# One core, attention and FP4 FFN: output projection on split fp32r operands, and a shared last inner chunk in the FFN's down projection

## The chip, the cores and the metric

The program runs on one core of one Trainium2 chip. Its time is device time in microseconds (us). Instructions run on TensorE (PE, with its weight loads as PEld), VectorE (DVE), ScalarE (ACT), GpSimd (POOL), and the sync engine's DMA queue (SP). Lower is better.

## The reference, cut to what matters

8 sequences of 1024 tokens with 256 features, 16 heads of 16. The FFN has 704 inner columns, and every operand of its products goes through a blockwise FP4 quantise and dequantise.

```python
qkv = tokens @ qkv_w.T + qkv_b                       # (8, 1024, 768)
q, k = rotate(q), rotate(k)                          # rotary, then divided by their norms
attn = softmax(einsum('bhqd,bhkd->bhqk', q, k) * 0.25)
out  = einsum('bhqk,bhkd->bhqd', attn, v)            # (8, 1024, 256)
x = layernorm(x + out @ out_w.T + out_b)
h = silu(fp4(x) @ fp4(w_gate).T) * (fp4(x) @ fp4(w_up).T)   # 704 inner columns
x = layernorm(x + fp4(h) @ fp4(w_down).T)
```

## The kernel before

The 8192 tokens are 64 tiles of 128. One software pipeline runs over steps `u` (81 of them, `STEPS`), and every engine has its own hand-written order of work within a step; nothing is scheduled by a planner. In a full step PE does, for one (sequence, group of 4 heads, half of the queries), the scores and the product with the values in 8 blocks, and between these blocks the projections of other tiles: q, k and v of tile `u`, the attention projection of tile `u - 13` (`C1`), gate and up of tile `u - 15` (`C2`), transposes of the gated row and the down projection of tile `u - 16` (`C3`). Attention starts at `u = 8` (`ATTN`), and the steps after `u = 63` have no new tile to project.

fp32 products are made in one of two ways. `project_parts` (L391) takes both operands split in a high and a low fp32r part and issues three matmuls per 128-deep chunk: hi*hi, lo*hi, hi*lo. `attention_projection` (L454) uses plain fp32 operands `onT` and `wout`, two matmuls in the program, which the trace shows as four PE instructions. The high part is written by ACT from PSUM, the low part by DVE (PSUM minus the high part).

The places that the steps of the prediction name:

- DVE `divide` (L788 to L792) makes `onT = oraw * osum` near the end of a step, from what SP's DMAs brought (L336, L339). `attention_projection` uses it one step later.
- DVE `hqT_parts(t, 1)` (L866) writes the low part of the two last inner chunks of the down projection. `qk_projection` (L472) must wait for it, since the bank `BA` that it writes holds the transposed rows until then. The 704 inner columns fill five chunks and half of a sixth; the rest of the sixth is zero (memsets at L718).
- POOL runs, in order: `low_parts` (L229, two instructions, after ACT's `qk_high`, L584), two small pairs for the layer norms (L1026, L1030), `bias_x` (L1019), then in the next step `rotate_cosine` (L238), `inverse_norms` (L1009, and the slow L1012), `rotate` (L245).
- DVE `normalise` (L777) needs L1012 and L245; ACT's `qk_high` needs L777; POOL's `low_parts` needs `qk_high`.
- SP waits for the first of the two `low_parts` instructions, then issues two transposes (L281, L285), four loads for `divide` (L336, L339) and the load of `xb` (L343), one behind the other.

## Time and profile before

| | us |
|---|---|
| median of 3 runs | 1645.15 (1644.76 to 1645.36) |
| the profiled execution | 1644.34 |
| its span | 1642.6 |

| engine | busy us | share |
|---|---|---|
| PE | 1509.6 | 92% |
| ACT | 1322.7 | 81% |
| DVE | 1199.4 | 73% |
| POOL | 884.9 | 54% |

Busy time is a sum over a whole run with four stretches: a head up to about 88 us without attention, a ramp up to about 305 us in which the FFN's weights are quantised and the FFN starts, 47 full steps of 22.8 us up to about 1374 us, then 8 steps without new tiles, and from about 1530 us a tail without attention. A busy PE is not PE at its peak, because the ends of matmuls are modelled; the distance between the starts of two instructions tells more than their durations. PE's granted clock is 1.00 from 300 to 1500 us and 0.86 in the last stretch.

### The profile page before, as it was taken

To read this page: it belongs to the slowest core of one execution; us is meant where nothing else is said; L and a number is where in the kernel's file an instruction comes from. 1 tells how busy PE (TensorE), PEld (TensorE's weight loads), DVE (VectorE), ACT (ScalarE), POOL (GpSimd) and SP (SyncE) were. 2 spreads that over 40 slices of the span, in tenths; PEclk is the share of its full clock that TensorE was granted. 3 is DMA by queue.
4 is the path that set the end of the run, shared out by engine and by line. 5 is a ranking of instruction groups with operands and counts; after the bars stand their busy time and mean duration, and the time that the engine had idled before them with its cause. 6 is when DMAs were issued, how large, how long until landed. Compare 5 with 4: busy or idle time off the path is not lost.

```text
span 1642.6 us, 30116 instructions
## 1 busy us (share of the span) xinstructions
PE 1509.6 (92%) x10402; PEld 810.8 (49%) x10402; DVE 1199.4 (73%) x2778; ACT 1322.7 (81%) x1758; POOL 884.9 (54%) x679
## 2 busy tenths in 40 slices
PE   3477789999999999999999999999999999999765
PEld 2322224555555555555555555555555555555665
DVE  4565467777777777777777777877778777666886
ACT  1178879988899888998889998898988899999321
POOL 5645546666566665666656666666665664111210
PEclk9989989999999999999999999999999999999887
DMA  3312232222222222222222222222222221111100
GB/s 99 67 43 59 62 69 63 56 65 69 66 72 56 63 69 65 73 60 59 69 66 72 55 63 69 66 72 61 58 69 66 72 58 54 40 40 39 52 23 13
DMA packets 235239, 99.22 MB, mean 60 GB/s; under 512 B 158544, under 2 KB 226256, under 8 KB 235088
## 3 DMA queue, kind: packets, MB, share of 16 engines
q1 hardware_dynamic: 234656, 96.45, 22.8%
q8 instruction: 83, 1.36, 0.4%
q10 hardware_dynamic: 432, 0.85, 0.2%
q14 instruction: 68, 0.56, 0.1%
HBM read 38.01 MB, written 25.69 MB: 39 GB/s over the span
## 4 chain that ended last, share of the span: by engine, by line
PE 81%; DVE 6%; ACT 6%; issue 4%; DMA 1%; SPq 1%; POOL 0%; DVEq 0%; POOLq 0%; ACTq 0%
PE bank L395 34%; PE pv L387 25%; PE scores L372 15%; ACT prob L558 4%; PE bank L401 4%; PE bank L462 3%; DMA osum<-inverse_sums 1%; ACT qk L584 1%; DVE qk L229 1%; DVE h_v L706 1%; DVE h_am L697 1%; DVE h_v L711 0%; DMA prob<-in_qkv_wT 0%; DVE h_v L709 0%; ACT h_e L606 0%
## 5 line engine op out<-in xcount | busy, mean ns | idle before, releaser
L558 ACT ACTIVATE prob<-scores 128x1024 f32<-128x1024 f32 x1024 | 994.7, 1029 | 91.9 <-PE scores L372 90.5
L387 PE MATMUL pv<-prob,vbuf 128*32 128x512 f32 x4096 | 500.1, 606 | 0.0
L1012 POOL TENSOR_TENSOR rnorm<-ssqc,mhalf 128x32 f32<-128x32 f32 x64 | 363.8, 5684 | 5.4
L372 PE MATMUL scores<-qT,kT 64*128 64x512 f16 x2048 | 328.9, 385 | 38.1 <-ACT prob L558 36.4
L1026 POOL TENSOR_TENSOR ve<-mv,epsb 128x1 f32<-128x1 f32 x128 | 68.4, 534 | 439.1 <-DVE mv L810 374.9
L372 PEld LDWEIGHTS scores<-qT,kT 64*128 64x128 f16 x2048 | 80.3, 93 | 346.7 <-ACT prob L558 258.0
L387 PEld LDWEIGHTS pv<-prob,vbuf 128*32 128x32 f32 x4096 | 107.8, 110 | 260.1 <-issue 259.9
L229 POOL TENSOR_TENSOR qk<-rot_c,qk 128x512 f16<-128x512 f32 x112 | 131.6, 1197 | 178.1 <-ACT qk L584 178.1
L395 PE MATMUL bank<-wgu_hi,xqT_hi 128*128 128x352 f32 x512 | 193.1, 377 | 18.4 <-DVE xqT_lo L832 18.4
L395 PE MATMUL bank<-wgu_hi,xqT_lo 128*128 128x352 f32 x512 | 168.8, 330 | 0.0
L395 PE MATMUL bank<-wgu_lo,xqT_hi 128*128 128x352 f32 x512 | 168.0, 328 | 0.0
L840 DVE SCALAR_TENSOR_TENSOR h<-h,bank 128x352 f32<-128x352 f32 x128 | 66.7, 521 | 121.4 <-ACT h L599 120.9
L395 PE MATMUL bank<-wqkv_hi,xT_hi 128*128 128x512 f32 (+1 forms) x256 | 100.6, 393 | 51.1 <-DVE vbuf L751 31.8
L395 PE MATMUL bank<-wdn_hi,hqT_hi 128*128 128x256 f32 x384 | 127.2, 331 | 12.4 <-DVE hqT_lo L866 7.5
L395 PEld LDWEIGHTS bank<-wgu_hi,xqT_hi 128*128 128x128 f32 x512 | 99.5, 194 | 59.8 <-issue 40.2
L395 PE MATMUL bank<-wdn_hi,hqT_lo 128*128 128x256 f32 x384 | 108.9, 284 | 0.0
L395 PE MATMUL bank<-wdn_lo,hqT_hi 128*128 128x256 f32 x384 | 108.7, 283 | 0.0
L606 ACT ACTIVATE h_e<-h_v 128x704 bf16<-128x704 f32 (+1 forms) x77 | 57.0, 740 | 58.4 <-DVE h_v L706 58.4
L395 PEld LDWEIGHTS bank<-wgu_hi,xqT_lo 128*128 128x128 f32 x512 | 100.2, 196 | 0.0
L395 PEld LDWEIGHTS bank<-wgu_lo,xqT_hi 128*128 128x128 f32 x512 | 99.3, 194 | 0.0
L599 ACT ACTIVATE h<-bank 128x352 f32<-128x352 f32 x128 | 61.6, 481 | 44.9 <-PE bank L395 44.9
L395 PEld LDWEIGHTS bank<-wdn_hi,hqT_hi 128*128 128x128 f32 x384 | 73.1, 190 | 48.9 <-issue 38.7
(84 smaller groups left out, 2673.9 us busy)
## 6 DMA issues: line engine op xcount, KB each, us to landing
attn_outT<-osb SPq DMA_DIRECT2D x64, 256.0 KB, 2.0
xT_s<-in_xT SPq DMA_DIRECT2D x64, 128.0 KB, 2.2
oraw<-attn_outT SPq DMA_DIRECT2D x128, 64.0 KB
osum<-inverse_sums SPq DMA_DIRECT2D x128, 64.0 KB
xb<-in_x SPq DMA_DIRECT2D x64, 128.0 KB, 2.5
out<-y SPq DMA_DIRECT2D x64, 128.0 KB, 1.9
h<-in_gate_up_w SPq DMA_DIRECT2D x11, 128.0 KB, 2.1
kT<-qk SPq DMA_TRANSPOSE x64, 3.2
```

The costliest lines, as they stand in the source:

```text
L229: eng.tensor_tensor(dst, qkn[:, heads, :][:, :, None, :].broadcast_to([P, H, 2, HD]), high_slots(t)[:, which, :, :, :], ALU.subtract).then ...
L372: last = pe.matmul(scores[:, p, ab, :], kT[rows, k_pair + p, j * P:(j + 1) * P], qT[rows, q_pair + p, :], start=True, stop=True, tile_posi ...
L387: last = pe.matmul(pv[r:r + 2 * HD, :], values, prob[:, (a * KB + j) % 3, hh, :], start=j == 0, stop=j == KB - 1, tile_position=(0, r))
L395: last = pe.matmul(out_, lhsT[l][:, c, :], rhs[w][:, c, cols], start=(c, l, w) == (0, 0, 0), stop=(c, l, w) == (of - 1, 0, 1))
L401: last = pe.transpose(out_[:, k * P:(k + 1) * P], src[:, c * P:(c + 1) * P], ident[:])
L462: last = pe.matmul(BB[:, 0:D], onT[:, c, :], wout[:, c, :], start=c == 0, stop=c == DC - 1)
L558: act.activation(prob[:, (a * KB + j) % 3, 2 * p:2 * p + 2, :], scores[:, p, :, :], ACT.Exp, scale=SM_SCALE).then_inc(S["act_exp"], 1)
L599: act.activation(h[:, t % 2, i * HALF:(i + 1) * HALF], BB[:, 0:HALF], ACT.Tanh, scale=0.5)\
L606: act.activation(e, v, ACT.Abs, scale=STEP_SCALE).then_inc(S[name], 1)
L840: dve.scalar_tensor_tensor(row, row, 1.0, BB[:, 0:HALF], ALU.add, ALU.mult)\
L1012: pool.tensor_tensor(rnorm[:, t % 2, :], ssqc[:], mhalf[:].broadcast_to([P, 2 * H]), ALU.pow)\
L1026: pool.tensor_tensor(ve[:], mv[:, 1:2], epsb[:], ALU.add).then_inc(S[name], 1)
```

## The change

The attention projection uses `project_parts` with `onT_hi`, `onT_lo`, `wout_hi`, `wout_lo`: six fp32r matmuls per tile in the place of two fp32 ones. `divide` writes its product back into `oraw`; POOL makes `onT_hi` from it (`attention_high`), and DVE makes `onT_lo` in the next step (`attention_low`). `wout` is loaded into `y2` and split by two DVE instructions at `u = 8`.

The last 64 inner columns of a row are copied behind themselves (POOL's `repeat_columns` for the gated rows, DVE for the two row blocks of `down_w`), so that after the transposes the sixth chunk has them twice. In `hqT_hi` the lower 64 partitions keep the high part and the upper 64 are overwritten with the low part; `wdn_hi` has the high part twice and `wdn_lo` is zero in its upper half. The sixth chunk then needs two matmuls, not three. DVE's L866 becomes two instructions.

```diff
     IC = -(-I // P)
+    HP = I - (IC - 1) * P
+    assert 2 * HP == P
     HALF = I // 2
...
         wqkv_hi, wqkv_lo = sb("wqkv_hi", [P, DC, 3 * D], F32R), sb("wqkv_lo", [P, DC, 3 * D], F32R)
-        wout = sb("wout", [P, DC, D])
+        wout_hi, wout_lo = sb("wout_hi", [P, DC, D], F32R), sb("wout_lo", [P, DC, D], F32R)
         wgu_hi = sb("wgu_hi", [P, DC, 2 * I], F32R)
...
         osum = sb("osum", [P, DC, P])
-        onT = sb("onT", [P, DC, P])
+        onT_hi, onT_lo = sb("onT_hi", [P, DC, P], F32R), sb("onT_lo", [P, DC, P], F32R)
         x1 = sb("x1", [P, 4, D])
...
         h = sb("h", [P, 2, IC * P])
-        hqT_hi, hqT_lo = sb("hqT_hi", [P, IC, P], F32R), sb("hqT_lo", [P, IC, P], F32R)
+        hqT_hi, hqT_lo = sb("hqT_hi", [P, IC, P], F32R), sb("hqT_lo", [P, IC - 1, P], F32R)
         y2 = sb("y2", [P, 2, D])
...
             "vec_norm": ["norm"],
-            "vec_sums": ["recip"], "vec_c0": ["onT"],
+            "vec_sums": ["recip"], "vec_c0": ["onT", "lo"], "pool_c0": ["hi"], "vec_wo": ["hi", "lo"], "pool_hc": ["copy"], "vec_wc": ["copy"],
             "vec_c1": ["y", "stats", "aggr"],
...
             "vec_gate": ["s0", "h0", "s1", "h1"],
-            "vec_hq": QUANT, "vec_hT": ["a", "b"],
+            "vec_hq": QUANT, "vec_hT": ["a", "c", "b"],
             "vec_c4": ["y", "stats", "aggr", "out"],
-            "vec_w": QUANT, "vec_wg": ["lo"], "vec_wd": ["a", "b"],
+            "vec_w": QUANT, "vec_wg": ["lo"], "vec_wd": ["a", "c", "b"],
             "rot_c": ["rot_c"], "rot": ["rot"], "lo": ["lo_k", "lo_q"],
...
                 rows = down_w[w * P:(w + 1) * P, :] if w < DC else gate_up_w[(w - DC) * P:(w - DC + 1) * P, :]
+                if w == 0:
+                    sp.wait_ge(su_vec, 2)
                 sp.dma_start(h[:, w % 2, 0:weight_shape(w)[0]], rows).then_inc(d_w[w % 2], 16)
...
             sp.dma_start(sinb[:], rope_sin.rearrange("p (t d) -> p t d", t=KB)).then_inc(d_table, 16)
-            for dst, src in ((ident[:], identity), (wout[:], out_wT.rearrange("(c p) n -> p c n", p=P)),
+            for dst, src in ((ident[:], identity), (y2[:], out_wT.rearrange("(c p) n -> p c n", p=P)),
                              (outb[:], out_b.partition_broadcast(P))):
...
                 if t is not None:
-                    wait(sp, "vec_c0", "onT", t - 1)
+                    wait(sp, "vec_c0", "lo", t - 1)
                     if t % QT == 0:
...
                 for c in chunks:
-                    for l, w in ((0, 0), (1, 0), (0, 1)):
+                    for l, w in ((0, 0), (0, 1)) if c == IC - 1 else ((0, 0), (1, 0), (0, 1)):
                         last = pe.matmul(out_, lhsT[l][:, c, :], rhs[w][:, c, cols], start=(c, l, w) == (0, 0, 0),
...
                 else:
+                    wait(pe, "pool_hc", "copy", t)
                     wait(pe, "vec_hT", "a", t)
...
                     return
-                wait(pe, "vec_c0", "onT", t)
+                wait(pe, "vec_c0", "lo", t)
                 wait(pe, "vec_gate", "s1", t - 2)
...
                     wait(pe, "vec_wd", "b", DC - 1)
-                for c in range(DC):
-                    last = pe.matmul(BB[:, 0:D], onT[:, c, :], wout[:, c, :], start=c == 0, stop=c == DC - 1)
-                last.then_inc(S["pe_c1"], 1)
+                    wait(pe, "vec_wo", "lo", 0)
+                project_parts(BB[:, 0:D], (onT_hi, onT_lo), (wout_hi, wout_lo), slice(0, D), range(DC), DC)\
+                    .then_inc(S["pe_c1"], 1)
 
...
                     transposes(BB, h[:, w % 2, :], range(4)).then_inc(S["pe_wd"], 1)
+                    wait(pe, "vec_wc", "copy", w)
                     transposes(BC, h[:, w % 2, :], range(4, IC)).then_inc(S["pe_wd"], 1)
...
 
-            for i in range(2):
-                dve.memset(h[:, i, I:IC * P], 0.0).then_inc(su_vec, 1)
+            dve.memset(h[HP:P, 0, 0:D], 0.0).then_inc(su_vec, 1)
+            dve.wait_ge(su_vec, 1)
+            dve.tensor_copy(wdn_lo[HP:P, IC - 1, :], h[HP:P, 0, 0:D]).then_inc(su_vec, 1)
             dve.wait_ge(d_wqkv, 16 * DC)
...
                 dve.wait_ge(d_oraw, 16 * N_ORAW * (t + 1))
+                dve.tensor_tensor(oraw[:], oraw[:], osum[:], ALU.mult).then_inc(S["vec_c0"], 1)
+
+            def attention_low(t):
+                if t is None:
+                    return
+                wait(dve, "pool_c0", "hi", t)
                 wait(dve, "pe_c1", "attn_out", t - 1)
-                dve.tensor_tensor(onT[:], oraw[:], osum[:], ALU.mult).then_inc(S["vec_c0"], 1)
+                dve.tensor_tensor(onT_lo[:], oraw[:], onT_hi[:], ALU.subtract).then_inc(S["vec_c0"], 1)
 
...
                     wait(dve, "act_hT", "b", t)
-                    dve.tensor_tensor(hqT_lo[:, 4:IC, :], second_half(BA), hqT_hi[:, 4:IC, :], ALU.subtract)\
+                    rows = second_half(BA)
+                    dve.tensor_tensor(hqT_lo[:, 4, :], rows[:, 0, :], hqT_hi[:, 4, :], ALU.subtract)\
+                       .then_inc(S["vec_hT"], 1)
+                    dve.tensor_tensor(hqT_hi[HP:P, 5, :], rows[HP:P, 1, :], hqT_hi[HP:P, 5, :], ALU.subtract)\
                        .then_inc(S["vec_hT"], 1)
...
                          lambda: wait(dve, "act_we", "e", w), lambda: None, *part)
+                if 7 in part and w < DC:
+                    wait(dve, "vec_w", "out", w)
+                    dve.tensor_copy(h[:, w % 2, I:IC * P], h[:, w % 2, I - HP:I]).then_inc(S["vec_wc"], 1)
 
...
                     wait(dve, "act_wd", "b", w)
-                    dve.tensor_tensor(wdn_lo[:, 4:IC, columns], second_half(BC), wdn_hi[:, 4:IC, columns],
+                    rows = second_half(BC)
+                    dve.tensor_tensor(wdn_lo[:, 4, columns], rows[:, 0, :], wdn_hi[:, 4, columns], ALU.subtract)\
+                       .then_inc(S["vec_wd"], 1)
+                    dve.tensor_tensor(wdn_lo[0:HP, 5, columns], rows[0:HP, 1, :], wdn_hi[0:HP, 5, columns],
                                       ALU.subtract).then_inc(S["vec_wd"], 1)
...
                     continue
+                if u == ATTN:
+                    dve.wait_ge(d_late, 16 * N_LATE)
+                    dve.tensor_copy(wout_hi[:], y2[:]).then_inc(S["vec_wo"], 1)
+                    wait(dve, "vec_wo", "hi", 0)
+                    dve.tensor_tensor(wout_lo[:], y2[:], wout_hi[:], ALU.subtract).then_inc(S["vec_wo"], 1)
                 a, t0, t1, tq = item(u, ATTN + 1), item(u, C0), item(u, C1), item(u, CQ)
...
                 first_norm(tq)
+                attention_low(t1)
                 if u > ATTN:
...
 
+            def attention_high(t):
+                if t is None:
+                    return
+                wait(pool, "vec_c0", "onT", t)
+                wait(pool, "pe_c1", "attn_out", t - 1)
+                pool.tensor_copy(onT_hi[:], oraw[:]).then_inc(S["pool_c0"], 1)
+
+            def repeat_columns(t):
+                if t is None:
+                    return
+                wait(pool, "vec_hq", "out", t)
+                pool.tensor_copy(h[:, t % 2, I:IC * P], h[:, t % 2, I - HP:I]).then_inc(S["pool_hc"], 1)
+
             def bias_x(t):
...
                     continue
+                repeat_columns(item(u, C3))
                 if u > ATTN and tb is not None:
...
                 bias_x(tx)
+                attention_high(item(u, C0))
 
```

POOL before, in the middle of the run, from the second pair of a layer norm to `rotate` of the next step:

```order
L1026 TENSOR_TENSOR ve<-mv,epsb 128x1
L1030 TENSOR_TENSOR rs<-ve,mhalf 128x1
L1019 TENSOR_TENSOR xb<-xb,outb 128x256
L238 TENSOR_TENSOR rot_c<-qk,cosb 128x512
L1009 TENSOR_SCALAR ssqc<-ssq 128x32
L1012 TENSOR_TENSOR rnorm<-ssqc,mhalf 128x32
L245 TENSOR_TENSOR rot_c<-rot_c,rot_s 128x512
```

The same place after the change:

```order
L1067 TENSOR_TENSOR ve<-mv,epsb 128x1
L1071 TENSOR_TENSOR rs<-ve,mhalf 128x1
L1060 TENSOR_TENSOR xb<-xb,outb 128x256
L1048 CAST onT_hi<-oraw 128x256
L1054 COPY h<-h 128x64
L240 TENSOR_TENSOR rot_c<-qk,cosb 128x512
L1037 TENSOR_SCALAR ssqc<-ssq 128x32
L1040 TENSOR_TENSOR rnorm<-ssqc,mhalf 128x32
L247 TENSOR_TENSOR rot_c<-rot_c,rot_s 128x512
```

Two instructions stand between `bias_x` (xb) and `rotate_cosine` (rot_c from qk), ahead of everything that leads to `rotate`.

DVE before, from `divide` into the next step, in the middle of the run:

```order
L792 TENSOR_TENSOR onT<-oraw,osum 128x256
L714 TENSOR_TENSOR h<-h_v,h_sc 128x704
L832 TENSOR_TENSOR xqT_lo<-bank,xqT_hi 128x256
L770 TENSOR_REDUCE ssq<-rot_s 128x32
L817 TENSOR_SCALAR x<-x,mv,rs 128x256
L762 TENSOR_TENSOR rot_s<-qk,sinb 128x512
L697 TENSOR_REDUCE x_am<-x 128x16
```

The same place after the change:

```order
L798 TENSOR_TENSOR oraw<-oraw,osum 128x256
L720 TENSOR_TENSOR h<-h_v,h_sc 128x704
L845 TENSOR_TENSOR xqT_lo<-bank,xqT_hi 128x256
L777 TENSOR_REDUCE ssq<-rot_s 128x32
L830 TENSOR_SCALAR x<-x,mv,rs 128x256
L805 TENSOR_TENSOR onT_lo<-oraw,onT_hi 128x256
L769 TENSOR_TENSOR rot_s<-qk,sinb 128x512
L703 TENSOR_REDUCE x_am<-x 128x16
```

`divide` writes `oraw`, and the low part of the attention rows (onT_lo) stands between the layer norm (x) and `rotate_sine` (rot_s).

PE before, at the attention projection of a full step, behind the first chunk of the down projection:

```order
L395 MATMUL bank<-wdn_lo,hqT_hi 128x256
L462 MATMUL bank<-wout,onT 128x256 x2
L395 MATMUL bank<-wqkv_hi,xT_hi 128x512
L395 MATMUL bank<-wqkv_hi,xT_lo 128x512
L395 MATMUL bank<-wqkv_lo,xT_hi 128x512
```

The same place after the change:

```order
L399 MATMUL bank<-wdn_lo,hqT_hi 128x256
L399 MATMUL bank<-wout_hi,onT_hi 128x256
L399 MATMUL bank<-wout_hi,onT_lo 128x256
L399 MATMUL bank<-wout_lo,onT_hi 128x256
L399 MATMUL bank<-wout_hi,onT_hi 128x256
L399 MATMUL bank<-wout_hi,onT_lo 128x256
L399 MATMUL bank<-wout_lo,onT_hi 128x256
L399 MATMUL bank<-wqkv_hi,xT_hi 128x512
```

The fp32 pair is replaced by six fp32r matmuls of the same width, still ahead of the q and k projection.

## Rows read from the trace of the kernel before

**Rows 1.** The page: busy time of the engines, and the chain that ended last.
```profile
PE 1509.6 (92%) x10402; PEld 810.8 (49%) x10402; DVE 1199.4 (73%) x2778; ACT 1322.7 (81%) x1758; POOL 884.9 (54%) x679
...
PE 81%; DVE 6%; ACT 6%; issue 4%; DMA 1%; SPq 1%; POOL 0%; DVEq 0%; POOLq 0%; ACTq 0%
```

**Rows 2.** Timeline, PE: start, duration, instruction, count; around two attention projections.
```profile
805.07 0.28 PE L395 MATMUL bank<-wdn_lo,hqT_hi 128*128 128x256 f32 x1
805.19 1.03 PE L462 MATMUL bank<-wout,onT 128*128 128x256 f32 x4
806.24 0.47 PE L395 MATMUL bank<-wqkv_hi,xT_hi 128*128 128x512 f32 x1
806.54 0.40 PE L395 MATMUL bank<-wqkv_hi,xT_lo 128*128 128x512 f32 x1
...
964.64 1.02 PE L462 MATMUL bank<-wout,onT 128*128 128x256 f32 x4
965.32 0.58 PE L395 MATMUL bank<-wqkv_hi,xT_hi 128*128 128x512 f32 x1
965.74 0.39 PE L395 MATMUL bank<-wqkv_hi,xT_lo 128*128 128x512 f32 x1
```

**Rows 3.** Timeline, DVE, full steps; in brackets idle time before it and its releaser.
```profile
799.12 0.55 DVE L732 TENSOR_TENSOR xT_lo<-xT_s,xT_hi 128x256 fp32r<-128x256 f32 x1 [1.30 <-ACT xT_hi L566]
...
800.39 0.68 DVE L777 TENSOR_TENSOR rot_c<-rot_c,rnorm 128x512 f32<-128x512 f32 x1
801.61 0.52 DVE L840 SCALAR_TENSOR_TENSOR h<-h,bank 128x352 f32<-128x352 f32 x1 [0.54 <-ACT h L599]
...
803.81 1.39 DVE L714 TENSOR_TENSOR x_v<-x_v,x_sc 128x256 f32<-128x256 f32 x1
...
805.67 0.42 DVE L866 TENSOR_TENSOR hqT_lo<-bank,hqT_hi 128x256 fp32r<-128x256 f32 x1
...
811.68 0.88 DVE L714 TENSOR_TENSOR h<-h_v,h_sc 128x704 f32<-128x704 f32 x1
...
814.89 0.70 DVE L762 TENSOR_TENSOR rot_s<-qk,sinb 128x512 f32<-128x512 f32 x1
...
963.19 0.41 DVE L714 TENSOR_TENSOR x_v<-x_v,x_sc 128x256 f32<-128x256 f32 x1
```

**Rows 4.** Timeline, POOL, the same stretch.
```profile
798.11 1.27 POOL L245 TENSOR_TENSOR rot_c<-rot_c,rot_s 128x512 f32<-128x512 f32 x1
802.60 2.32 POOL L229 TENSOR_TENSOR qk<-rot_c,qk 128x512 f16<-128x512 f32 x2 [3.22 <-ACT qk L584]
...
811.73 1.44 POOL L1019 TENSOR_TENSOR xb<-xb,outb 128x256 f32<-128x256 f32 x1
813.12 1.28 POOL L238 TENSOR_TENSOR rot_c<-qk,cosb 128x512 f32<-128x512 f32 x1
814.75 0.38 POOL L1009 TENSOR_SCALAR ssqc<-ssq 128x32 f32<-128x32 f32 x1 [0.34 <-DVE ssq L770]
815.21 5.69 POOL L1012 TENSOR_TENSOR rnorm<-ssqc,mhalf 128x32 f32<-128x32 f32 x1
```

**Rows 5.** Timeline of ACT and of SP's queue, the same stretch.
```profile
801.44 1.09 ACT L584 ACTIVATE qk<-rot_c 128x1024 f16<-128x1024 f32 x1
...
803.85 1.28 SPq L281 DMA_TRANSPOSE kT<-qk  x1
```

**Rows 6.** POOL's L1019 over the whole run: ns min/median/max, first and last start.
```profile
L1019 POOL TENSOR_TENSOR xb<-xb,outb x64: 728/1213/1488, 196.9 to 1586.1; 128x256 f32<-128x256 f32 x64
```

**Rows 7.** Groups by line, shapes apart: busy us, mean ns, idle before.
```profile
L1001 POOL MEMSET vbuf<- 128x4592 f32 x1 | 3.9, 3925 | 0.3 <-POOLq L1085 0.3
...
L792 DVE TENSOR_TENSOR onT<-oraw,osum 128x256 f32<-128x256 f32 x64 | 27.2, 425 | 41.8 <-DMA osum<-inverse_sums 41.5
```

**Rows 8.** The chain in order of time, at the first attention step.
```profile
86.12 0.69 DVE rot_c L777
```

**Rows 9.** Timeline, PE, in the tail.
```profile
1550.88 0.38 PE L395 MATMUL bank<-wdn_hi,hqT_hi 128*128 128x256 f32 x1 [0.81 <-DVE hqT_lo L866]
```

## The prediction

> **What bounds the kernel now.** The page comes first. PE is busy 92% of the span, and the chain that ended last runs over PE for 81% [rows 1]. Read alone, that says that each PE microsecond saved is a microsecond won. Both figures rest on modelled ends of matmuls, so the next view is PE's timeline around the attention projection, read by the distance from start to start [rows 2]. In step 805 the four fp32 instructions start at 805.19, the q and k projection at 806.24, and its second matmul at 806.54: 1.35 us in all. In step 964 the same work takes 965.74 - 964.64 = 1.10. The difference is a wait. DVE's L866, the low part for which the q and k projection waits, ends in step 805 at 805.67 + 0.42 = 806.09, just ahead of 806.24 [rows 2, 3]. Step 805 is the usual one, step 964 the rare one. So in nearly every full step PE stands for about 0.25 us behind DVE at this place, and the page calls it busy.
>
> Next, why DVE is late. Two places before L866 stands L714 on x_v. It takes 1.39 us in step 805 and 0.41 in step 963 for one shape [rows 3]. POOL's pair L229 runs meanwhile, from 802.60 to 804.92 [rows 4], and L714 ends at 805.20, 0.28 after it. A DVE instruction that reads two SBUF operands waits here until POOL's instruction is over. It goes the other way too: POOL's L1019 started at 811.73 and took 1.44, while DVE's L714 on h ran from 811.68 to 812.56 [rows 3, 4]; alone it takes 0.73, its least [rows 6].
>
> The Trainium skill, SBUF — State Buffer, section "SBUF: two separate sides", calls the pair of ports that DVE and GpSimd share an exclusive lock held for a whole instruction, taken by DVE operations with two SBUF inputs when GpSimd reads SBUF. By that rule, the trace agrees (1.39 against 0.41 us).
>
> Last, the loop that closes over a step. ACT's qk_high (801.44) starts POOL's low_parts (802.60); SP issues its first transpose at 803.85, when the first half of that pair is done, and then loads for divide and for xb one by one [rows 4, 5]; divide waits for them, 41.5 us over the run [rows 7]; DVE's L714 on h and POOL's L1019 follow (811.68, 811.73), then L238 (813.12), L1009 (814.75), L1012 (815.21, 5.69 us), L245, then on DVE L732, two more and L777, then ACT again [rows 3, 4]. No PE work is in this loop. Its free time is small. L1009 waited 0.34 for DVE. L777 ends at 801.07 and ACT starts at 801.44, of which about 0.35 is free. L732 is tied to L245: it ends at 799.67, 0.29 after L245's end at 799.38. So this loop has about 0.7 us to spare.
>
> **The change part by part,** against the profiled execution's own 1644.34 us (the median is 0.81 above it).
>
> PE, attention projection. Six fp32r matmuls, 0.12 from start to start (805.07 to 805.19, 256 columns) [rows 2], are 0.72; with 0.23 for the first matmul of 512 columns (965.74 to the next, estimated as twice 0.12) it is 0.95 where 1.35 stood. The gain is 0.40 if the DVE wait falls away too, and 0.15 if only the streaming counts. If L866 still gates, it is nothing.
>
> PE, last inner chunk: one matmul less, 0.12 per step. It lies just ahead of the next scores, on PE's path. PE in all: 0.12 to 0.52 per step, over 47 full steps 6 to 24 us, if PE set the step.
>
> DVE, L866 in two: from 512 columns in about 0.69 (L762's 0.70) [rows 3] and 256 in 0.42, 256 columns more cost 0.28, so 128 columns cost 0.28 each; instructions overlap by 0.08, so the pair ends at 0.20 + 0.28 = 0.48, 0.06 later than before. PE is gated 0.06 later.
>
> POOL, two copies more between L1019 and L238. No row shows a copy on POOL. Bounds: two-operand additions take 0.73 at 256 columns and 1.27 at 512 [rows 4, 6], thus 2.1 ns per column and 0.19 fixed. A memset of 4592 columns takes 3.93 [rows 7], 0.86 ns per column. With one source, 256 + 64 columns cost at least 0.27 and two times 0.19: 0.65. At the two-operand price they cost 0.73 + 0.32 = 1.05. I take 0.70, near the lower end, because a copy moves one operand as the memset does. A gain is excluded: nothing leaves POOL.
>
> The Trainium skill, GPSIMD Engine Reference, section 3.1, gives 1.03 cycles per element for light one-input bodies and 2.6 for tensor_tensor. At 1.2 GHz this would make the two copies an estimated 0.27 us plus dispatch, the lower end; no run here shows it yet.
>
> DVE, onT_lo, ahead of rotate_sine (L762). It has two SBUF operands, 256 columns, 0.33 after overlap. L238 would end at 814.40 + 0.70 = 815.10; onT_lo is ready at 814.89 and must wait like L714, so it ends at 815.10 + 0.28 = 815.38, and L762 0.61 later, with a squeezed-in L1009 near 816.05 where it ended at 815.59. L1012 reads SBUF and could only start in earnest after L762, so it, and L245, come 0.45 later. 0.35 of that is free. The loop gets longer by 0.10 us per step, to about 22.87: 47 x 0.10 = 4.7 us. PE, with 0.12 to 0.52 less, then waits for ACT through the scores, and its gain is not collected.
>
> Waits added elsewhere: PE's waits for the POOL copy and for onT_lo are for work that ends 8 us or more earlier; SP's wait for onT_lo (in the place of onT) stands behind its transposes, for work done early in the step before. They cost nothing.
>
> Head: two DVE instructions over 512 columns at u = 8 stand ahead of L777, which lies on the chain at 86.12 [rows 8]. At 0.4 to 0.7 each, 1.1. The weights' copies and split instructions add some 0.4. In the four steps from u = 12 on, POOL's queue already runs without a pause, and the onT_hi copy (0.41) adds up to 1.6; I take 1.5. Sum +3.0. The memsets and the copy at the start lie under the first loads.
>
> After 1374 us no new tiles come, and the loop above is gone. The dropped matmul gives 8 x 0.12 = 0.9 less; PE waits for ACT behind the attention projection. Tail: PE waits for L866 (0.81 us at 1550.88) [rows 9], on a serial chain of DVE, where the split costs its 0.20: 8 x 0.20 = +1.6, less 0.2 at the end: +1.4.
>
> Sum: 4.7 + 3.0 - 0.9 + 1.4 = +8.2; 1644.3 + 8.2 = 1652.5, **taken as 1652**.
>
> **The rivals.** *A, PE sets the step.* The chain [rows 1] speaks for it, the gap at L866 and the loop without PE against it. If the later qk_high lets DVE's L714 win against POOL's second L229 (as in step 963: L866 comes early and PE is free), and POOL's copies find room, the step shrinks by 0.52: -24 + 3.5 = 1623. Half of it, 0.2 per step, gives 1637.
> *B, the copies are cheap and find room.* At 0.50 together the loop has its old length, L866 gates 0.06 later and the dropped matmul gives 0.12 back: 47 x -0.06 = -3, with +3.5 elsewhere: 1645. It decides below 0.60 us for the pair.
> *C, slower by much.* Copies at 1.05 or more, or a fp32 to fp32r cast that costs as much as an addition of two operands, with a hold by DVE of up to 0.76 (1488 - 728 ns) [rows 6]. The loop takes every 0.1 us above 0.60: at 1.05, 0.45 per step, +21 + 3.5 = 1669. With a hold in half of the steps 1685.
> *D, the change adds as much PE time as it takes*: six matmuls might not pack at 0.12. They have the form of those at 805.07, so this gets 2%, inside B.
>
> **How the numbers follow.** The forecast (loop longer by 0.05 to 0.25 us per step, 1648.5 to 1660) has 0.42. B (1642 to 1648.5) has 0.24, A 0.20, C 0.14. The range leaves out half of A (full PE gain) and the dear half of C: 1635 to 1667. What this measurement can tell from no change is about 0.2%, 3.3 us. Slower by more: forecast and C, 0.55. Within: most of B, 0.22. Faster: A and the rest of B, 0.23.
>
> **What would show it.** Right: L245 starts later against low_parts of its step, L732 is held longer, ACT's L584 follows L777 within 0.05 us, the PE records show the attention projection in six starts 0.12 apart, and the full step measures 22.8 to 23.0. The q and k projection's gap behind L866 may fall away without a gain. Wrong: a full step below 22.7 with L238 later all the same would mean that the loop has more room than 0.7 us, or that PE is in it. POOL rows for onT_hi above 0.6 us would mean C.

## The result, and the profile after

| | before | after |
|---|---|---|
| median, us | 1644.53 (1642.78 to 1647.19, 20 runs) | 1652.14 (1644.93 to 1658.01, 20 runs) |
| the profiled execution | 1644.34 | 1652.1 |
| its span | 1642.6 | 1650.3 |

The changed kernel is slower: ratio 1.0043 with an interval of 1.0035 to 1.0052. The forecast was 1652. The time was right, and that was luck: the largest term of its sum was wrong. The spread is 13 us against 4 here, but in the experiments the kernel before spreads over 10 us too (1640.78 to 1650.95 in 31 runs). What is peculiar to the changed kernel is that 18 of its 20 runs lie from 1650.19 up and two at 1644.93 and 1645.16, with nothing between.

The page of the changed kernel, its busy times and the chain that ended last (compare [rows 1]):

```profile
PE 1494.8 (91%) x10466; PEld 809.2 (49%) x10466; DVE 1253.8 (76%) x2912; ACT 1323.0 (80%) x1758; POOL 905.7 (55%) x807
...
issue 30%; PE 30%; POOL 17%; DVE 11%; ACT 8%; DMA 2%; SPq 1%; POOLq 0%; DVEq 0%; ACTq 0%
```

PE has 14.8 us less work, and the profiled execution takes 7.7 us more. The chain now runs over POOL for 17% where it had none. Taken at its word, that says that POOL's longer row sets the step. The experiments below show that it doesn't; where two paths through a step have nearly one length, the chain follows one of them and does not tell by how little.

The timeline of PE in the changed kernel, at the attention projection of a full step (start, duration, instruction, and in brackets the idle time before it with its releaser), which answers to [rows 2]:

```profile
808.86 0.28 PE L399 MATMUL bank<-wout_hi,onT_hi 128*128 128x256 f32 x1
808.98 0.28 PE L399 MATMUL bank<-wout_hi,onT_lo 128*128 128x256 f32 x1
...
809.45 0.28 PE L399 MATMUL bank<-wout_lo,onT_hi 128*128 128x256 f32 x1
810.10 0.47 PE L399 MATMUL bank<-wqkv_hi,xT_hi 128*128 128x512 f32 x1 [0.37 <-DVE hqT_hi L882]
810.40 0.39 PE L399 MATMUL bank<-wqkv_hi,xT_lo 128*128 128x512 f32 x1
```

The six matmuls start 0.12 apart, so a seventh could have started at 809.57. PE goes on at 810.10, behind L882, which ended at 809.94. The profile prints 0.37 of this wait (from the modelled end, 809.73); in [rows 2] it printed none. From the first start to the q and k projection it is 1.24 us, where it was 1.05: the faster projection is all waited away, and 0.19 more.

DVE and POOL around it, which answer to [rows 3] and [rows 4]:

```profile
803.97 0.69 DVE L784 TENSOR_TENSOR rot_c<-rot_c,rnorm 128x512 f32<-128x512 f32 x1
...
807.48 1.39 DVE L720 TENSOR_TENSOR x_v<-x_v,x_sc 128x256 f32<-128x256 f32 x1
...
809.34 0.28 DVE L880 TENSOR_TENSOR hqT_lo<-bank,hqT_hi 128x128 fp32r<-128x128 f32 x1
809.65 0.29 DVE L882 TENSOR_TENSOR hqT_hi<-bank,hqT_hi 64x128 fp32r<-64x128 f32 x1
...
815.29 0.88 DVE L720 TENSOR_TENSOR h<-h_v,h_sc 128x704 f32<-128x704 f32 x1
...
818.74 0.43 DVE L805 TENSOR_TENSOR onT_lo<-oraw,onT_hi 128x256 fp32r<-128x256 f32 x1
819.09 0.75 DVE L769 TENSOR_TENSOR rot_s<-qk,sinb 128x512 f32<-128x512 f32 x1
```

```profile
815.42 1.35 POOL L1060 TENSOR_TENSOR xb<-xb,outb 128x256 f32<-128x256 f32 x1
816.72 0.40 POOL L1048 CAST onT_hi<-oraw 128x256 fp32r<-128x256 f32 x1
817.07 0.24 POOL L1054 COPY h<-h 128x64 f32<-128x64 f32 x1
817.26 1.28 POOL L240 TENSOR_TENSOR rot_c<-qk,cosb 128x512 f32<-128x512 f32 x1
818.59 0.38 POOL L1037 TENSOR_SCALAR ssqc<-ssq 128x32 f32<-128x32 f32 x1
819.06 5.46 POOL L1040 TENSOR_TENSOR rnorm<-ssqc,mhalf 128x32 f32<-128x32 f32 x1
```

Three things are to be seen. The pair that took L866's place starts 0.31 apart and ends at 809.94, 0.60 after its start; L866 took 0.42. POOL's two copies move L240 back by 0.54 (816.72 to 817.26), and yet L1040 starts 3.64 after L1060, where L1012 started 3.48 after L1019. L1037 no longer waits for DVE, and L1040 started 0.03 ahead of DVE's L769 and took 5.46, where L1012 stood behind L762 and took 5.69. That is the rule over the 46 full steps: 5.45 or 5.46 in 43 of them, and 5.69 or 5.70 in all 46 before. From the start of `bias_x` to the end of the slow instruction, behind which `rotate` starts, it is 3.64 + 5.46 = 9.10 against 3.48 + 5.69 = 9.17: the loop without PE did not get longer.

ACT's qk_high confirms it:

```profile
805.11 1.08 ACT L590 ACTIVATE qk<-rot_c 128x1024 f16<-128x1024 f32 x1
```

It starts 0.45 after `normalise` ended (803.97 + 0.69); before it was 0.37. Had the loop been the bound, it would start within 0.05. The median over the 46 steps is 0.45 too, but in 11 of them it does start within 0.05 (in 5 before). These steps are hardly longer than the others: all irregular steps together lengthen the 46 by 0.2 us (mean 22.84, median 22.83).

By stretch, from the first matmul of a q and k projection to the next (before; after; difference): up to the start of the full stretch 305.43; 307.70; +2.3. Its 46 steps to the last one 1047.18; 1050.63; +3.45, with 22.76 and 22.83 for the usual step. From there to the end of the last product with the values 175.2; 174.4; -0.8. The tail behind it 114.7; 117.6; +2.8. The sum is +7.7.

### The profile page after: what moved, and what is told of

It reads as the page before. It is cut to its first block, busy times and chain, and to the rows that moved or that the text cites. A ratio compares the mean times of both kernels' runs of the same rounds, so it can differ in the third digit from the quotient of the medians.

```text
span 1650.3 us, 30633 instructions
## 1 busy us (share of the span) xinstructions
PE 1494.8 (91%) x10466; PEld 809.2 (49%) x10466; DVE 1253.8 (76%) x2912; ACT 1323.0 (80%) x1758; POOL 905.7 (55%) x807
## 3 DMA queue, kind: packets, MB, share of 16 engines
q1 hardware_dynamic: 234656, 96.45, 22.7%
## 4 chain that ended last, share of the span: by engine, by line
issue 30%; PE 30%; POOL 17%; DVE 11%; ACT 8%; DMA 2%; SPq 1%; POOLq 0%; DVEq 0%; ACTq 0%
PE bank L399 15%; PE pv L391 8%; ACT prob L564 6%; PE scores L376 5%; POOL qk L231 5%; POOL rot_c L247 2%; POOL rot_c L240 2%; POOL ve L1067 2%; PE bank L405 2%; POOL rs L1071 2%; POOL rnorm L1040 2%; POOL xb L1060 1%; DVE h_am L703 1%; DVE x_v L720 1%; DMA osum<-inverse_sums 1%
## 5 line engine op out<-in xcount | busy, mean ns | idle before, releaser
L1040 POOL TENSOR_TENSOR rnorm<-ssqc,mhalf 128x32 f32<-128x32 f32 x64 | 353.3, 5520 | 5.4
L739 DVE TENSOR_TENSOR xT_lo<-xT_s,xT_hi 128x256 fp32r<-128x256 f32 x64 | 35.2, 551 | 85.9 <-ACT xT_hi L572 85.6
```

What stands on the lines that cost most here:

```text
L739: dve.tensor_tensor(xT_lo[:], xT_s[:], xT_hi[:], ALU.subtract).then_inc(S["vec_xs"], 1)
L1040: pool.tensor_tensor(rnorm[:, t % 2, :], ssqc[:], mhalf[:].broadcast_to([P, 2 * H]), ALU.pow)\
```

## The experiments

Each kernel was timed beside the kernel before, and ratios are to that. Line numbers in rows are each kernel's own.

### One half of the change at a time

*attn_only* has the split attention projection alone, *chunk_only* the shared last chunk alone.

> The attention part of the change alone: fp32r attention projection, onT_hi on POOL, onT_lo on DVE, wout split at step 8; the last inner chunk as before (three matmuls, one DVE instruction for both chunks). Theory G (gate): a full step is set by DVE's low part of the last inner chunks, which holds PE at the q and k projection. That instruction is untouched here, so the faster attention projection is not collected: full step 22.77 us as before, the DVE wait ahead of the q and k projection grows from about 0.25 to 0.6 us, head +2, tail 0: 1646.5 us (+2). Theory L (loop over POOL, the one of the prediction): onT_hi and onT_lo lengthen the loop, full step 22.85, 1650 us, with ACT's qk_high starting right behind DVE's normalise in every step. Theory P (PE sets the step): full step 22.37, 1628 us.

> The last-chunk part alone: columns repeated by POOL, two matmuls for the sixth chunk, DVE's low part in two instructions; the attention projection in plain fp32 as before. Theory G: the low part is ready 0.18 us later (as the trace of the changed kernel shows), the dropped matmul gives 0.12 back: full step 22.83, +3 in the 47 full steps, +2 in the tail, 1649.5 us. Theory L: one POOL copy of 0.24 us fits in the free time of the loop and nothing binds: full step 22.71 or less, 1643 us. Theory P: full step 22.65, 1639 us.

attn_only: 1644.98 us (12 runs), ratio 0.9999, interval 0.9986 to 1.0013. The usual step is 22.76, as before and as theory G had it. Timeline of PE and of DVE:

```profile
806.77 0.28 PE L397 MATMUL bank<-wout_hi,onT_hi 128*128 128x256 f32 x1
...
807.83 0.47 PE L397 MATMUL bank<-wqkv_hi,xT_hi 128*128 128x512 f32 x1 [0.18 <-DVE hqT_lo L874]
```

```profile
807.26 0.42 DVE L874 TENSOR_TENSOR hqT_lo<-bank,hqT_hi 128x256 fp32r<-128x256 f32 x1
```

From the first start to the q and k projection it is 1.06, where it was 1.05 with fp32: both times PE goes on 0.15 behind the end of DVE's low part (here 807.68). POOL had its additional cast here, and DVE its additional subtraction, at no cost to the step: 46 steps take 1047.31, before 1047.18.

chunk_only: 1646.45 us (12 runs), ratio 1.0016, interval 0.9997 to 1.0034. The usual step is 22.84, the length of the changed kernel, and the 46 take 1050.40, 3.2 more than before. Its DVE:

```profile
1012.66 0.28 DVE L874 TENSOR_TENSOR hqT_lo<-bank,hqT_hi 128x128 fp32r<-128x128 f32 x1
1012.97 0.29 DVE L876 TENSOR_TENSOR hqT_hi<-bank,hqT_hi 64x128 fp32r<-64x128 f32 x1
```

So the growth of the step comes from the half that removes a matmul: the pair ends 0.18 later than one instruction did, the dropped matmul gives 0.12 back, and 0.06 to 0.08 is left. Over 46 steps that is 3 to 3.5 us, as measured. The whole time is another matter. Theory G expected 1649.5; the median is 3 us lower, and its interval reaches down to no change. Four of the 12 runs take 1652.65 to 1655.24, the others 1641.68 to 1646.92.

### What the split costs, and why more than its columns

*before_split* is the kernel before with L866 in two instructions on all 128 partitions, and no other edit:

```diff
-                    dve.tensor_tensor(hqT_lo[:, 4:IC, :], second_half(BA), hqT_hi[:, 4:IC, :], ALU.subtract)\
+                    rows = second_half(BA)
+                    dve.tensor_tensor(hqT_lo[:, 4, :], rows[:, 0, :], hqT_hi[:, 4, :], ALU.subtract)
+                    dve.tensor_tensor(hqT_lo[:, 5, :], rows[:, 1, :], hqT_hi[:, 5, :], ALU.subtract)\
```

*after_full* is the changed kernel with its second instruction on all partitions. It overwrites a high part that the product needs, so it serves for its step alone:

```diff
-                    dve.tensor_tensor(hqT_hi[HP:P, 5, :], rows[HP:P, 1, :], hqT_hi[HP:P, 5, :], ALU.subtract)\
+                    dve.tensor_tensor(hqT_hi[:, 5, :], rows[:, 1, :], hqT_hi[:, 5, :], ALU.subtract)\
```

> The kernel before, with the one DVE instruction that writes the low part of the two last chunks (256 columns) made into two of 128 columns, over all 128 partitions and in the same place. Theory G1 (price of the prediction): two instructions overlap by 0.08 us, the second ends 0.06 us later than the single one, full step 22.83. Theory G2: the second instruction of the changed kernel started only after the first had ended, because it begins at partition 64, and with full partitions it overlaps as others do (G1's number, 22.83); Theory G3: any two such instructions stand 0.31 us apart, full step 22.95 with nothing dropped on PE.

> The changed kernel with the second of the two low-part instructions on all 128 partitions, not on the upper 64; it overwrites the high part of the last inner chunk in the lower 64 with the low part, so the output differs. In before_split two instructions on 128 partitions started 0.20 us apart, in the changed kernel the second starts 0.31 behind the first. If the start at partition 64 costs the difference, the spacing is 0.20 here and the step is 22.83 - 0.11 = 22.72. If it is that the instruction writes over its own input, the spacing stays 0.31 and the step 22.83.

Single executions, whose times decide nothing: 1648.58 and 1644.23 us. Timeline of DVE, before_split and then after_full:

```profile
810.41 0.28 DVE L867 TENSOR_TENSOR hqT_lo<-bank,hqT_hi 128x128 fp32r<-128x128 f32 x1
810.61 0.28 DVE L868 TENSOR_TENSOR hqT_lo<-bank,hqT_hi 128x128 fp32r<-128x128 f32 x1
```

```profile
806.00 0.28 DVE L880 TENSOR_TENSOR hqT_lo<-bank,hqT_hi 128x128 fp32r<-128x128 f32 x1
806.20 0.28 DVE L882 TENSOR_TENSOR hqT_hi<-bank,hqT_hi 128x128 fp32r<-128x128 f32 x1
```

Both pairs are 0.20 apart. The step of before_split is 22.82, 0.06 over the kernel before: the price that the prediction gave the split. The step of after_full is 22.71, 0.12 under the changed kernel, with everything else in place. Since it too writes over its own input, that is not what costs the 0.11. What is left is that the instruction covers partitions 64 to 127 alone, behind one that covers all: it then started only when the first was over (809.34 + 0.28 = 809.62, start 809.65), with no overlap.

Is it the change of the range, or where the range starts? The trace of the changed kernel has a pair that tells: L935 and L937 split the weights in the same way, but the second covers partitions 0 to 63.

```profile
130.22 0.28 DVE L935 TENSOR_TENSOR wdn_lo<-bank,wdn_hi 128x128 fp32r<-128x128 f32 x1
130.42 0.27 DVE L937 TENSOR_TENSOR wdn_lo<-bank,wdn_hi 64x128 fp32r<-64x128 f32 x1
```

These start 0.20 apart, like pairs on all partitions. So fewer partitions do not cost the overlap; the start at partition 64 does, as far as these traces show. L880 and L882 are 0.31 to 0.32 apart in all 64 pairs of the run. The overlap is lost once more behind L882: L712, on all partitions again, starts at 809.98, 0.04 after L882's end, where in after_full it starts 0.08 before it.

### Does POOL's row set the step?

*after_pool2* adds two copies of 128x128 on POOL, behind the onT_hi copy:

```diff
+                for k in range(2):
...
+                    pool.tensor_copy(spare[:], cosb[:].rearrange("p t d -> p (t d)")).then_inc(S["pool_sp"], 1)
```

> The changed kernel with two more copies of 128 columns on POOL, behind onT_hi, in each step (about 0.38 us each with its wait, 0.75 together; they feed nothing). Theory L: the loop over POOL, DVE's normalise, ACT's qk_high and SP exists and had 0.42 us free in the changed kernel; it is now longer by 0.3, full step 23.1 to 23.2, ACT's qk_high starts 0.04 us behind the end of normalise, 1665 us. Theory N: POOL is off every path with more room than that, full step 22.83, 1652 us.

1665.64 us (4 runs), ratio 1.0127, interval 1.0107 to 1.0147. Timeline of POOL, DVE and ACT:

```profile
803.79 0.65 POOL L1053 COPY spare<-cosb 128x128 f32<-128x128 f32 x2
```

```profile
813.95 0.68 DVE L785 TENSOR_TENSOR rot_c<-rot_c,rnorm 128x512 f32<-128x512 f32 x1
```

```profile
814.67 1.06 ACT L591 ACTIVATE qk<-rot_c 128x1024 f16<-128x1024 f32 x1
```

qk_high now starts 0.04 behind `normalise`, in all 46 steps within 0.1, and the mean step is 23.10, +0.26. So the loop without PE exists, and it binds when POOL gets 0.65 more. Of the 0.45 that qk_high stood behind `normalise`, 0.04 is the least that any step shows, so 0.41 was free; 0.65 less 0.41 is 0.24, near the measured 0.26. The steps are no longer of one length, though: the median is 22.89, single ones take up to 24.57, and late loads have a part in the mean. In its usual step the changed kernel itself has those 0.41 to spare.

### Take the gate away

If DVE's low part gates PE, moving it earlier must give the matmuls' gain. In *before_reorder* and *after_reorder* one line of DVE's order moves: the low part goes ahead of the reciprocal and the scaling of the gated row's block maxima (`quantize_h`, parts 2 and 3), and so it stands right behind the multiplication on x_v that POOL holds up. The order of the multiplications stays, also in the kernels further down, one of whose expectations says otherwise.

```diff
-                quantize_h(t2, 2, 3)
                 hqT_parts(t3, 1)
+                quantize_h(t2, 2, 3)
```

> The kernel before with the same one edit of DVE's order. Theory G: the wait of about 0.25 us at the q and k projection goes (1.35 us from the start of the attention projection to the second q and k matmul becomes 1.10): full step 22.5, 1632.5 us. Theory P (the page's reading, PE busy throughout): PE's streaming is not shortened, full step 22.77, 1644.5 us.

> The changed kernel with one edit: DVE does the low part of the last two inner chunks before the reciprocal and scaling of the gated row's block maxima, not behind them, so it is ready about 0.6 us earlier. No work is added or removed. Theory G: PE is no longer held at the q and k projection; the full step falls by about 0.5 us, to 22.3 to 22.4, until PE or ACT or the POOL loop (0.42 us free) is next: 1628 to 1632 us. Theory L: the loop over POOL is not touched, the full step stays at 22.83: 1652 us.

before_reorder: 1639.96 us (8 runs), ratio 0.9967, interval 0.9953 to 0.9980. after_reorder: 1643.51 us (12 runs), ratio 0.9994, interval 0.9979 to 1.0009. Timeline of PE, before_reorder and then after_reorder:

```profile
825.73 1.03 PE L462 MATMUL bank<-wout,onT 128*128 128x256 f32 x4
826.40 0.59 PE L395 MATMUL bank<-wqkv_hi,xT_hi 128*128 128x512 f32 x1
```

```profile
824.51 0.28 PE L399 MATMUL bank<-wout_hi,onT_hi 128*128 128x256 f32 x1
...
825.22 0.40 PE L399 MATMUL bank<-wqkv_hi,xT_hi 128*128 128x512 f32 x1
825.46 0.40 PE L399 MATMUL bank<-wqkv_hi,xT_lo 128*128 128x512 f32 x1
```

The gate is gone in both. The usual steps are 22.50 and 22.28, so the change does save PE time, 0.22 per step: 0.12 for the dropped matmul and 0.10 for the attention projection. Neither time came out as expected. In before_reorder ten steps take 22.7 to 23.2, so that the mean is 22.62 and the time 7 us above the expected 1632.5. Between the two kernels the 46 steps would give 10 us, but after_reorder's mean step is 22.55, since every few steps one takes 22.8 to 23.9. SP's queue and DVE in one of them:

```profile
399.12 1.73 SPq L340 DMA_DIRECT2D oraw<-attn_outT  x1
400.89 0.58 SPq L343 DMA_DIRECT2D osum<-inverse_sums  x1
```

```profile
403.88 0.43 DVE L798 TENSOR_TENSOR oraw<-oraw,osum 128x256 f32<-128x256 f32 x1 [2.10 <-DMA osum<-inverse_sums]
...
406.30 1.50 DVE L805 TENSOR_TENSOR onT_lo<-oraw,onT_hi 128x256 fp32r<-128x256 f32 x1
```

One issue took 1.73 where its like take 0.57 to 0.62. `divide` waited 2.10 for it, the onT_lo subtraction then met POOL's L240 (406.19 to 407.51) and took 1.50 for 0.43, and the step was late. Of the ten steps of after_reorder from 22.79 up, seven hold an issue of more than 0.7. The others have another cause; in the one from 825.2 on (23.48) all issues of loads for it take 0.62 or less, and `divide` waits 1.45 for loads that land late. So the lever at DVE was right, and the loop without PE became the next thing in line, with SP's row of loads behind the two transposes in it. Timeline of DVE and ACT in an undisturbed step of after_reorder:

```profile
820.07 0.69 DVE L784 TENSOR_TENSOR rot_c<-rot_c,rnorm 128x512 f32<-128x512 f32 x1
```

```profile
820.79 1.06 ACT L590 ACTIVATE qk<-rot_c 128x1024 f16<-128x1024 f32 x1
```

Here qk_high starts 0.03 behind `normalise`, and it is within 0.1 of it in 31 of the 46 steps; in before_reorder in 13. At 22.28 the loop has no room left for a late issue. That is the place where POOL's and DVE's additional work does cost something: not in the changed kernel, but as soon as PE is freed in it.

### Loads ahead of the transposes

*before_loads* and *after_loads* are the two reordered kernels with SP's two transposes moved behind the loads of `divide` and of xb. In *before_loads2* and *after_loads2* this holds except in the first step of a sequence, where the old order stays:

```diff
+                for t in (u - 2, u - 1) if u % KB == 0 else ():
+                    if (u > ATTN and t == u - 1) or u == ATTN:
+                        transpose(t)
...
+                for t in (u - 2, u - 1) if u % KB else ():
+                    if (u < ATTN and t == u - 2) or u > ATTN and t == u - 1:
+                        transpose(t)
```

> The kernel before with both edits, DVE's order and SP's order. Theory L: steps of 23.0 to 23.2 go, all full steps 22.50, 1635 us; against the changed kernel with both edits this shows what the change is worth where nothing else sets the step (0.15 + 0.12 - nothing = 0.27 per step less, 22.25, and 4 more in head and tail). Theory D: 1640 us as with the DVE edit alone.

> The changed kernel with the DVE edit (low part of the last inner chunks ahead of the reciprocal) and, on SP, the two transposes of a step moved behind the loads for divide and xb, so those no longer wait for POOL's low_parts. Theory L: the steps of 22.8 to 23.9 us that come every few steps with the DVE edit alone are one slow DMA issue (1.73 for 0.58 us) in a loop without room; with SP out of the loop they go, the mean full step falls from 22.55 to 22.3, 1632 us. Theory D: they come from something else (landing times, locks between DVE and POOL), and stay: 1643 us. Transposes land 3.5 us later; if scores wait for them it shows at the first step of each 4 or 8.

> The kernel before, with DVE's two multiplications in the other order (h ahead of x_v in the place ahead of the lock) as in the run before_loads, and SP's two transposes behind the loads of divide and of xb, except in the first step of a sequence, where the old order stays. If the steps of 26 to 28 us at the start of a sequence in before_loads (28.37 at 459.30) came from a key transpose that was issued too late, they go back to about 22.5, and the whole gives 1635 to 1638 us: 46 steps at 22.50 in the place of 22.77 are -12.2, minus 1 to 4 for what still is irregular at the boundaries. If the long steps had another cause, the time stays near 1647.8.

> The changed kernel with the same two edits. The theory that DVE gates PE by its low part of the last inner chunk and that the six fp32r matmuls are worth 0.40 us and the dropped one 0.12: without the gate a step is 22.28 throughout, 0.22 below before_loads2, and the whole is 1630 to 1634 us, so 0.3% below before_loads2 and 0.6 to 0.9% below the kernel before. The rival that POOL's longer row is the bound of the step: the steps stay irregular with a mean of 22.5 or more, and the time is that of after_reorder or after_loads, 1643 to 1645.

before_loads: 1647.79 us, ratio 1.0022 (1.0011 to 1.0033). after_loads: 1644.80 us, ratio 0.9998 (0.9985 to 1.0011), 12 runs each. Both were expected faster, 1635 and 1632. Nearly all steps are 22.49 and 22.28, without the irregular ones, and qk_high stands 0.45 behind `normalise` in after_loads. But one step for each sequence takes 23.8 to 28.4 us, five in each kernel. PE in after_loads:

```profile
466.29 0.60 PE L376 MATMUL scores<-qT,kT 64*128 64x512 f16 x4 [2.89 <-DMA kT<-qk]
```

The scores of a new sequence need the key transpose of the last step at once; in all other steps a transpose has time. With that exception:

| | median, us | ratio | usual step | mean of 46 steps |
|---|---|---|---|---|
| before_loads2 | 1630.35 (4 runs) | 0.9912 (0.9896 to 0.9929) | 22.49 | 22.51 |
| after_loads2 | 1628.77 (4 runs) | 0.9902 (0.9888 to 0.9917) | 22.28 | 22.37 |

This is 0.9% for a move of a few lines, more than any form of the change gave or cost at the old order. before_loads2 is faster than its expectation (1635 to 1638) because its head is 3.4 us shorter too, up to the full stretch 302.08 for 305.43. DVE of after_loads2 has the pair at 0.31 apart still, and PE does not wait for it:

```profile
818.55 0.28 DVE L883 TENSOR_TENSOR hqT_lo<-bank,hqT_hi 128x128 fp32r<-128x128 f32 x1
818.86 0.29 DVE L885 TENSOR_TENSOR hqT_hi<-bank,hqT_hi 64x128 fp32r<-64x128 f32 x1
```

The change on top of it was expected to give 0.3%. The two intervals overlap, so no gain is shown. In the profiled executions the 46 steps take 1028.8 against 1035.4, 6.5 less of the 9.7 that 0.21 per step would give (single steps of up to 24.28, mostly the first of a sequence, take back the rest, with `divide` waiting 2.4 us for its loads in one of them), and the head takes 3.5 more, the stretch behind the full steps 1.1 and the tail 2.8.

*after_best* moves the two instructions that split wout from `u = 8` to `u = 3`.

> after_loads2 with the two instructions that split wout at u = 3, where DVE has nothing that PE waits for, in the place of u = 8. If the 0.7 us that the step at 100 us got longer in the changed kernel is these two instructions, the first q and k projection of the full stretch comes 0.6 to 0.8 earlier than in after_loads2, and the whole is 0.6 to 0.8 us less: 1629 to 1633. If they are hidden there, nothing changes.

1629.51 us (4 runs), ratio 0.9899 (0.9883 to 0.9914). Against after_loads2 (1628.77) there is no difference that these runs show. The q and k projection of step 8 starts at 101.00, 1.26 earlier than in after_loads2, more than was expected. But after_loads2 has this place later than most kernels with the split at u = 8; the changed kernel has it at 101.33, and the kernel before at 100.61. That of step 7 starts at 81.7 where it was 80.7: the 1.1 us were mostly moved and not hidden. The time lies in the expected range, but the gain that the range stood for is not shown.

## Why the prediction was right, and where it was wrong

The forecast of 1652 was met by luck. Its sum was 4.7 + 3.0 - 0.9 + 1.4; the profiled execution shows 3.45 + 2.3 - 0.8 + 2.8. The first term came from a path that does not bind, and what lengthened the steps stands in the prediction as an effect of 0.06 that the dropped matmul more than pays for.

**DVE's L866 holds PE in the usual step.** Right. attn_only left the step at 22.76 although its projection is shorter; before_reorder took 0.26 out of the step by moving the low part alone.

**Attention projection worth 0.40 with the wait gone, 0.15 by streaming.** The second figure was the better one. Ungated, from its start to the second matmul of the q and k projection it is 825.73 to 826.83 (0.67 + 0.42, 1.10 with rounding) in before_reorder and 824.51 to 825.46 (0.95) in that step of after_reorder; in after_loads2, where all steps are alike, it is 0.71 + 0.29 = 1.00. The gain is 0.10 where all steps are alike. It does not lie in the six matmuls, which take 0.71 to the q and k projection where the fp32 ones take 0.67, but in the distance from that projection's first matmul to its second, 0.29 for 0.42. "If L866 still gates, it is nothing" is what happened.

**The dropped matmul, 0.12.** Right: before_split (22.82) and after_full (22.71) differ by 0.11, and have the same pair on DVE.

**L866 in two costs 0.06.** Its size was wrong in the changed kernel, 0.18, because the second instruction, on the upper 64 partitions, does not overlap with the first. With full partitions it is 0.06, as worked out from overlaps in [rows 3]. This is the term that was mis-sized. Had I set 0.18 - 0.12 = +0.06 per step there and nothing for the loop, the steps would have come to +2.8, against +3.45.

**POOL's copies, 0.70 together.** Near: 0.40 and 0.24 undisturbed. But the sum used 0.70 as the shift of what follows, and that is 0.54 from start to start. The means over the run:

```profile
L1048 POOL CAST onT_hi<-oraw 128x256 fp32r<-128x256 f32 x64 | 29.4, 460 | 0.0
...
L1054 POOL COPY h<-h 128x64 f32<-128x64 f32 x64 | 14.9, 234 | 24.4 <-DVE h L720 24.4
```

**The loop grows by 0.10 beyond its room, 47 x 0.10 = 4.7 us.** This is the step that failed. The prediction let DVE's subtraction for onT_lo wait for POOL's L238, and so put L762 and then L1012 0.45 later. By its sum L238 ends 3.42 after DVE's start on h (815.10 - 811.68), and DVE is ready at 3.21. In the trace L240 ends at 3.25 (818.54 - 815.29), and L805 starts at 3.45 and takes its 0.43 undisturbed. It was close: in 3 of the 46 steps L805 does wait and takes 1.5. Then L1040 goes ahead of L769 instead of waiting for it, which saves 0.23 of its 5.69. The copies fill the 0.34 that L1009 had waited. The room was there, and this part of the loop came out 0.07 shorter. In after_reorder the same loop does close; the fault was to have it close at a step of 22.8 already. The forecast's first sign, ACT within 0.05 us of `normalise`, did not come in the usual step (0.45); its second, a step of 22.8 to 23.0 with six starts 0.12 apart, did, for the other reason. The range of steps alone could not tell the two apart; the 0.45 at qk_high could.

**Rival A** (the gate goes, PE sets the step) is true of the loads2 kernels, not of this one. **Rival B** came nearest in mechanism: the copies found room and L866 still gated. It forecast 47 x -0.06, and the sign changed with the price of the pair. **Rival C** needs dearer copies; after_pool2 shows that more on POOL does lengthen the mean step, by about what goes beyond the free 0.41.

**Head +3.0:** +2.3. The way from step 7's q and k projection to that of step 8 grew by 1.2 (20.64 for 19.42), and the two wout instructions in it took 0.42 and 0.69, as priced. The rest can't be read from one execution each: before_split does the same work as the kernel before up to 280 us, and is 3.5 us later at 305. **Late stretch -0.9:** -0.8. **Tail +1.4:** +2.8. The wait for the low part in the tail is 1.15 where [rows 9] has 0.81. But what sets the tail's length is mostly something else. Windows from one such wait to the next, that is for one tile (length, busy us of PE, PEld, DVE, ACT and POOL, granted clock, DMA share, GB/s), first two of the kernel before, then two of the changed one, then one of chunk_only:

```profile
1566.61:1581.62 15.01, 10.20 (x54) 9.12 (x54) 13.19 (x35) 3.29 (x7) 3.18 (x5) 0.89 0.13 37
1581.62:1597.32 15.70, 11.23 (x55) 10.17 (x55) 13.28 (x35) 3.29 (x7) 3.18 (x5) 0.78 0.05 17
```

```profile
1557.56:1572.41 14.85, 9.91 (x56) 8.98 (x56) 13.77 (x37) 3.28 (x7) 3.76 (x7) 0.89 0.11 35
1572.41:1588.28 15.87, 10.93 (x55) 10.01 (x55) 13.86 (x37) 3.28 (x7) 3.76 (x7) 0.78 0.11 35
```

```profile
1568.09:1581.96 13.87, 8.87 (x53) 7.43 (x53) 13.34 (x36) 3.36 (x7) 3.43 (x6) 1.00 0.13 39
```

The granted clock goes between full and half in the tail, and the value of a window is the mean. With a stretch of 3.4 us at half clock (0.89) a tile takes 15.0 and 14.9 us, with 6.8 (0.78) it takes 15.7 and 15.9, and with none 13.9. It is not the mean alone: chunk_only's next tile takes 13.83 at 0.88, with the 3.4 us near its start and not in its second half. Tile for tile the kernel before and the changed one are 0.2 apart, in either direction. Chunk_only has the same pair on DVE as the changed kernel and the shortest tail of the three, 109.4 us for 114.7 and 117.6, with the clock up for longer. So the tail's +2.8 is not shown to come from the split. Why the clock stays up in one execution and not in another is open.

**What stays open.** The steps of the profiled executions explain 3.45 of the +7.6 between the medians. attn_only and chunk_only were profiled in executions of 1641.5 and 1641.7, among the fastest of each, so their tails can't be added up to the other 4. Their medians don't reach it either (0.0% and 0.2% against 0.4%). The changed kernel was not timed again beside them, and there is one trace for each kernel, so that two executions of one kernel can't be compared. Whether the tail's clock is what separates the runs near 1645 from those above 1650 is not shown.

## What to carry to other kernels

When an engine looks busy up to a wait, shortening its work gives nothing until the wait's releaser moves; read the distances from start to start, find the releaser, and move that first. Price the releaser's own instructions as closely as those that you take away: here a 0.12 us matmul was bought with 0.18 us on the engine that gates. When a loop seems to have just too little room, look for the place where its slack shows, here 0.45 us at qk_high, count it over all steps, and load it on purpose (after_pool2); the chain of the page named POOL in a kernel where POOL had room. And before a difference of some us is put down to an edit, compare the granted clock of the same piece of work: one tile of the tail took 13.9 us at full clock and 15.7 to 15.9 with 6.8 us of it at half.

## What was not expected of the hardware

- Two DVE instructions in a row on 128 partitions of 128 columns start 0.20 us apart. With the second on the upper 64 partitions it is 0.31, for half the data; with the second on the lower 64 it is 0.20.
- The hold between DVE and POOL is decided by a few hundredths of a us: L1040 started 0.03 ahead of L769 and took 5.46; L1012, behind L762, took 5.69.
- The issue of a load for `divide` on SP's queue takes 0.57 to 0.62 us, but over 0.7 in up to 12 of the 256 in a run (12 in before_reorder, none in after_loads and after_best; the longest 2.11, in after_pool2). The step with the 1.73 shown above took 23.94 for 22.28, as much as the change saves in seven.
- The tail behind the attention takes 109.4 to 118.7 us in the profiled executions of these kernels, with a granted clock of 0.88 in the shortest and 0.82 in the longest.
